# Attention and mixture-of-experts block in fp32 on one core: later loads of x, earlier copies of the values, regrouped scatters, a split tile, and sums of two chunks on GpSimd

**Profile.** One profiled execution on the slowest core, in us unless ns is written; L12 is line 12 of the kernel. 1 busy time (PEld: TensorE's weight loads), 2 busy tenths in 40 slices (PEclk: granted clock), 3 DMA queues, 4 the chain that ended last, 5 costly groups with the idle time before them and its releaser, 6 DMA issues. The chain is left out here.

```text
span 487.0 us, 11749 instructions
## 1 busy us (share of the span) xinstructions
PE 467.3 (96%) x3498; PEld 439.1 (90%) x3498; DVE 367.6 (75%) x1270; ACT 324.5 (67%) x809; POOL 245.1 (50%) x230
## 2 busy tenths in 40 slices
PE   8699999999999999999999999999989999999993
PEld 5699998999999999999999998888889999999992
DVE  5799999787786678686569599658857678866745
ACT  5788886877667677667677765668446565665522
POOL 1787886436232246435454226412876566566612
PEclk9999999999999999999999999999999999999998
DMA  8468660999400000000265645550176656765472
GB/s 243 124 207 258 203 195 23 358 369 369 154 2 1 23 14 37 26 26 27 63 236 173 217 143 180 180 174 27 74 169 124 104 94 105 116 115 71 55 195 87
DMA packets 61677, 65.26 MB, mean 134 GB/s; under 512 B 4976, under 2 KB 56496, under 8 KB 61616
## 3 DMA queue, kind: packets, MB, share of 16 engines
q1 hardware_dynamic: 52880, 53.30, 34.4%
q0 software_dynamic: 7872, 10.49, 12.5%
q10 hardware_dynamic: 864, 0.72, 0.5%
HBM read 31.58 MB, written 32.92 MB: 132 GB/s over the span
## 5 line engine op out<-in xcount | busy, mean ns | idle before, releaser
L552 POOL TENSOR_TENSOR by_sin<-by_sin,rope_sin 128x512 f32<-128x512 f32 x64 | 82.9, 1295 | 145.0 <-ACT by_sin L696 137.8
L1447 PE MATMUL bank<-xT_parts,qk_h 128*128 128x256 f32 x504 | 98.3, 293 | 0.1
L696 ACT ACTIVATE by_sin<-bank 64x512 f32<-64x512 f32 x128 | 75.9, 593 | 29.0 <-PE bank L1447 25.8
L1669 PE MATMUL bank<-xgT,gu_now 128*128 128x128 f32 x752 | 92.2, 276 | 0.7 <-ACT xgT L696 0.5
L653 POOL DMA_INDIRECT sum_d<-y,xg x44 | 70.0, 1590 | 41.7 <-ACT y L824 24.7
L1669 PEld LDWEIGHTS bank<-xgT,gu_now 128*128 128x128 f32 x752 | 87.7, 192 | 2.2 <-issue 2.1
L1447 PEld LDWEIGHTS bank<-xT_parts,qk_h 128*128 128x128 f32 x504 | 78.0, 191 | 0.4 <-DVE qk_l L1188 0.3
L718 ACT ACTIVATE prob<-score,row_bias 128x128 f32<-128x128 f32 (+1 forms) x128 | 57.0, 447 | 31.2 <-DVE row_bias L1032 30.0
L1447 PE MATMUL bank<-xT_parts,qk_l 128*128 128x256 f32 x252 | 71.3, 283 | 0.0
L1447 PE MATMUL bank<-wv_h,xT_parts 128*128 128x256 f32 x256 | 66.8, 324 | 1.6 <-ACT V L696 1.6
L1032 DVE CUSTOM_DVE_ANT_0 score<-bank,mask 128x128 f32<-128x128 f32 (+1 forms) x128 | 40.4, 352 | 21.0 <-issue 20.9
(11 more groups left out here) (204 smaller groups left out, 1071.5 us busy)
## 6 DMA issues: line engine op xcount, KB each, us to landing
rows_d<-blank SPq DMA_DIRECT2D x32, 576.0 KB, 7.4
gu_w<-_L_ffn_gate_up_proj_dram SPq DMA_DIRECT2D x16, 512.0 KB
xg<-rows_d SPq DMA_DIRECT2D x47, 144.0 KB, 2.6
dn_w<-in_L_ffn_down_proj_dram SPq DMA_DIRECT2D x16, 256.0 KB
raw_qk<-in_L_attn_wq_dram SPq DMA_DIRECT2D x16, 128.0 KB, 3.6
raw_qk<-in_L_attn_wk_dram SPq DMA_DIRECT2D x16, 128.0 KB, 3.7
raw_v<-in_L_attn_wv_dram SPq DMA_DIRECT2D x8, 256.0 KB, 2.7
raw_o<-in_L_attn_wo_dram SPq DMA_DIRECT2D x16, 128.0 KB, 2.5
```

What stands on the lines that cost most here:

```text
L552: pool.tensor_tensor(v, v, rope_sin[:, :].unsqueeze(1).broadcast_to([P, 2, T]), ALU.mult).then_inc(pool_sin, 1)
L696: return sc.activation(out, in_, ACT.Copy)
L1447: m = pe.matmul(out, lhs, rhs, start=first and i == 0, stop=last and i == len(terms) - 1, skip_group_check=not (first and last))
L1669: m = pe.matmul(ps_gu[i][:, (2 * s + r) * P:(2 * s + r + 1) * P], gu_now[:, i % 2, k, s, r * P:(r + 1) * P], xgT[:, i % XT, k, :], start=( ...
```

**Old kernel.**

- time before, median of 3 runs: 489.53 us (489.26 to 490.0)
- profiled execution, its own time: 488.77 us
- its span: 487.0 us
- mean granted TensorE clock: 0.996
- PE busy: 467.3 us, 96% of the span
- DVE busy: 367.6 us, 75%
- ACT busy: 324.5 us, 67%
- POOL busy: 245.1 us, 50%

**Computes.**

```python
x = L0_attn_x                                   # (4, 256, 256) fp32
x = x + _layernorm(_L0_attn_ref(_layernorm(x), wq, wk, wv, wo))
x = x + _layernorm(_L0_ffn_ref(_layernorm(x), router_weight, router_bias, gate_up, gate_up_bias, down, down_bias))

# attention, 16 heads of 128, causal, rotary q and k
q = einsum('bim,mhd->bhid', x, wq); k = ...; v = ...
s = einsum('bhid,bhjd->bhij', rope(q) * mult, rope(k) * mult) - 1e30 * mask
o = einsum('bhij,bhjd->bhid', softmax(s), v)
r = einsum('bhid,hdm->bim', o, wo)

# feed-forward, 16 experts, the best 4 of each token
logits = x @ router_weight.T + router_bias
top_val, top_idx = top_k(logits, 4); top_val = softmax(top_val)
glu = min(gate, 7) * sigmoid(1.702 * min(gate, 7))
out = einsum('etd,edh->eth', (clip(up, -7, 7) + 1) * glu, down) + down_bias
out = (out * router_scores.T[:, :, None]).sum(axis=0)
```

**Patch.** Six places. (1) SP issues the loads of x of batches 1 to 3 behind the loads of the weights of heads 5, 7 and 9, where they stood among the first loads; the statistics and normalisation of batch 3's x move from slot 12 to slot 28, and the order of the norms follows. (2) VectorE's rounding of the first output weights, high_o(0), moves behind rotate(2). (3) ScalarE copies the values of a pair of heads at the end of the odd slot, ahead of that slot's exponential, where it copied them at the top of the next slot. (4) GpSimd issues the last scatters in groups of three with the shifts of x between and behind them. (5) At the tenth tile ScalarE takes gelu(8) ahead of its placing of weights, TensorE's filling products go from 5 to 2, and tile 10 is turned between the two halves of tile 9's gate_up. (6) At the end GpSimd adds the two sums of chunks 1 and 2, so that TensorE adds one operand for them instead of two; TensorE's order there changes, and VectorE takes the statistics of chunk 3 ahead of the first finish.

```diff
--- before.py
+++ after.py
@@ -255,6 +255,7 @@
         pool_v = sem("pool_v")
         pool_o = sem("pool_o")
         pool_blank = sem("pool_blank")
+        pool_two = [sem(f"pool_two{u}") for u in range(3)]
         pool_table = sem("pool_table")
         pool_x = sem("pool_x")
 
@@ -332,7 +333,7 @@
         pe_gu = sem("pe_gu")
         pe_y = sem("pe_y")
 
-        NORMS = ([("x", u) for u in range(1, B)] + [n for u in range(B) for n in (("a", u), ("b", u))]
+        NORMS = ([("x", 1), ("x", 2), ("a", 0), ("b", 0), ("x", 3)] + [n for u in range(1, B) for n in (("a", u), ("b", u))]
                  + [("moe", u) for u in range(B)])
         APPLIED = [n for n in NORMS if n[0] != "a"]
 
@@ -348,7 +349,7 @@
 
         DVE_HEADS, DVE_PAIRS = 4, 1
 
-        X_SLOTS = (5, 10, 12)
+        X_SLOTS = (5, 10, H + 12)
 
         def qk_split(eng, h):
 
@@ -402,10 +403,7 @@
             load_v(0)
             load_qk(2)
             load_o(0)
-            load_x(1)
             load_o(1)
-            load_x(2)
-            load_x(3)
 
             def load_gu(e):
                 sp.dma_start(gu_w[:, e, :, :], gu_rows[e]).then_inc(dma_gu, 16)
@@ -432,6 +430,8 @@
                     sp.dma_start(rb[:, :], rb_d.unsqueeze(0).broadcast_to([P, E])).then_inc(dma_small, 16)
                     sp.dma_start(gub_rows[:, :], gub_d.rearrange("e (r c) -> (e r) c", r=2)).then_inc(dma_small, 16)
                     sp.dma_start(dnb[:, :], dnb_d).then_inc(dma_small, 16)
+                if h in (5, 7, 9):
+                    load_x((h - 3) // 2)
                 if h % 2 == 0 and h >= 6:
                     v_split(sp, h // 2 - 2)
                     load_v(h // 2 - 1)
@@ -614,8 +614,8 @@
                         low_v(h // 2 + 2)
                     if h + 1 < H:
                         low_o(h + 1)
-                    if h in X_SLOTS:
-                        power("x", X_SLOTS.index(h) + 1)
+                if n in X_SLOTS:
+                    power("x", X_SLOTS.index(n) + 1)
                 if b == 1:
                     if h == 2:
                         pool.wait_ge(dma_mask, 16)
@@ -665,15 +665,15 @@
             may_scatter(B - 1)
             scatter(6, 0)
             scatter(6, 1)
+            scatter(6, 2)
             shift_x(0)
-            scatter(6, 2)
             scatter(6, 3)
-            shift_x(1)
             scatter(7, 0)
             scatter(7, 1)
-            shift_x(2)
+            shift_x(1)
             scatter(7, 2)
             scatter(7, 3)
+            shift_x(2)
             shift_x(3)
             pool.wait_ge(dma_start, 16 * (B - 1))
             add_rows(0)
@@ -685,6 +685,12 @@
             pool.wait_ge(dma_start, 16 * B)
             for i in range(EARLY, LAST):
                 add_rows(i)
+
+            for u in (1, 2):
+                pool.wait_ge(dma_first[u], 16)
+                pool.wait_ge(dma_second[u], 16)
+                tiles = slice(2 * u, 2 * u + 2)
+                pool.tensor_tensor(sum_a[:, tiles, :], sum_a[:, tiles, :], sum_b[:, tiles, :], ALU.add).then_inc(pool_two[u], 1)
 
             for u in range(4):
                 root("moe", u)
@@ -856,8 +862,6 @@
             high_qk(5)
             for n in range(SLOTS - 3):
                 b, h = n // H, n % H
-                if n % 2 == 0 and n:
-                    values(n // 2)
                 if n + LEAD < SLOTS:
                     swap(n + LEAD)
                 probT_out(n)
@@ -866,8 +870,8 @@
                         high_qk(h + 6)
                     if h % 2 == 0 and h // 2 + 2 < H // 2:
                         high_v(h // 2 + 2)
-                    if h - 1 in X_SLOTS:
-                        normalise("x", X_SLOTS.index(h - 1) + 1, xn, x)
+                if n - 1 in X_SLOTS:
+                    normalise("x", X_SLOTS.index(n - 1) + 1, xn, x)
                 if b < B - 1 and h == 9:
                     xT_high(b + 1)
                 if b >= 1:
@@ -885,6 +889,8 @@
                         routeT_out(b - 1)
                     if h == (13 if b < B - 1 else 11):
                         start_out(b - 1)
+                if n % 2 == 1:
+                    values(n // 2 + 1)
                 if n + 2 < SLOTS:
                     softmax_exp(n + 2)
                 oT_high(n)
@@ -942,9 +948,9 @@
             gelu(7)
             weigh(6, experts[6])
             sc.wait_ge(dve_table, 1)
+            gelu(8)
             experts[EARLY] = place_gu(EARLY)
             weigh(7, experts[7])
-            gelu(8)
             xgT_out(EARLY)
             weigh(8, experts[8])
             for i in range(EARLY, TILE_MAX + 2):
@@ -965,6 +971,8 @@
                 sc.wait_ge(pe_sum, u + 1)
                 if u == 0:
                     sc.wait_ge(dve_two, 1)
+                elif u < 3:
+                    sc.wait_ge(pool_two[u], 1)
                 for i in range(2):
                     sc.activation(sum_b[:, 2 * u + i, :], ps_sum[u][:, i * M:(i + 1) * M], ACT.Identity,
                                   bias=minus_mean[:, 2 * n + i:2 * n + i + 1]).then_inc(act_moe, 1)
@@ -1270,11 +1278,11 @@
             rotate(1)
             dve.wait_ge(dma_mask, 16)
             row_max(0)
-            high_o(0)
             cosine(2)
             row_max(1)
             normalise_prob(0)
             rotate(2)
+            high_o(0)
             cosine(3)
             normalise_prob(1)
             rotate(3)
@@ -1287,12 +1295,12 @@
                 if b == 0:
                     if h + 1 < H:
                         high_o(h + 1)
-                    if h in X_SLOTS:
-                        u = X_SLOTS.index(h) + 1
-                        dve.wait_ge(dma_x[u], 16)
-                        row_stats(x, "x", u)
                     if h == 5:
                         small_tables()
+                if n in X_SLOTS:
+                    u = X_SLOTS.index(n) + 1
+                    dve.wait_ge(dma_x[u], 16)
+                    row_stats(x, "x", u)
                 if b >= 1:
                     if h == 1:
                         attn_stats(b - 1)
@@ -1431,8 +1439,8 @@
             moe_stats(0)
             moe_stats(1)
             moe_stats(2)
+            moe_stats(3)
             finish(0)
-            moe_stats(3)
             finish(1)
             finish(2)
             finish(3)
@@ -1790,12 +1798,13 @@
             down(7)
 
             pe.wait_ge(dve_table, 1)
-            keep_busy(ident[:, :], ones[:, :], 5, bank[6])
+            keep_busy(ident[:, :], ones[:, :], 2, bank[6])
             down(8)
             turn_tile(EARLY)
             keep_busy(ident[:, :], ones[:, :], 3, bank[6])
-            gate_up(EARLY)
+            gate_up(EARLY, [0])
             turn_tile(EARLY + 1)
+            gate_up(EARLY, [1])
             for i in range(EARLY + 1, TILE_MAX + 2):
                 if i + 1 < TILE_MAX:
                     turn_tile(i + 1)
@@ -1821,16 +1830,22 @@
                 return m
 
             pe.wait_ge(act_xgT, TILE_MAX)
-            for j in range(LATE):
+            for j in range(LATE - 1):
                 for u in range(4):
                     add_late(u, j, first=j == 0)
+            for u in range(3):
+                add_late(u, LATE - 1)
             pe.wait_ge(dve_two, 1)
             add_sum(0, sum_a, last=True).then_inc(pe_sum, 1)
-            for u in range(1, 4):
-                pe.wait_ge(dma_first[u], 16)
-                add_sum(u, sum_a)
-                pe.wait_ge(dma_second[u], 16)
-                add_sum(u, sum_b, last=True).then_inc(pe_sum, 1)
+            add_late(3, LATE - 1)
+            pe.wait_ge(pool_two[1], 1)
+            add_sum(1, sum_a, last=True).then_inc(pe_sum, 1)
+            pe.wait_ge(dma_first[3], 16)
+            add_sum(3, sum_a)
+            pe.wait_ge(pool_two[2], 1)
+            add_sum(2, sum_a, last=True).then_inc(pe_sum, 1)
+            pe.wait_ge(dma_second[3], 16)
+            add_sum(3, sum_b, last=True).then_inc(pe_sum, 1)
 
 
 # ---- launch: one core; inputs and outputs as the reference has them ----
```

**After the run.** Change in run time: -0.9%.

| | before | after |
|---|---|---|
| median | 489.39 us | 485.4 us |
| lowest to highest | 488.98 to 490.0 us | 484.35 to 485.62 us |
| profiled execution, its own time | 488.77 us | 485.5 us |
| its span | 487.0 us | 483.4 us |
| mean granted TensorE clock | 0.996 | 0.992 |

The ratio after to before is 0.991, with a 95% interval from 0.9894 to 0.9926: faster by 0.9%, some 4 us.

What follows compares the result with a forecast made beforehand. TensorE was taken to bound the kernel, busy 467.3 of 487.0 us. Head 2.3, attention 1.5, tenth tile 1.2 and tail 0.5 sum to 5.5 us: 489.5 becomes 484.0 us, range 481.0 to 487.2.

Steps and rivals of the forecast that it cites:

- head: First 30 us: waits for head 3's weights and the first turned probabilities shrink; up to 3.3 us, 2.3 kept.
- attention: Attention slots: batch 3's statistics leave crowded slot 12, and earlier copies of the values aim at 1.6 us; 1.5 kept.
- tenth tile: Tile 8's down product about 0.8 us forward, turning tile 10 between the halves removes 0.46 us; 1.2 kept.
- tail: End: TensorE saves two additions of about 0.86 us, but VectorE limits, gaining some 0.6 us; 0.5 kept.
- A reserve: Head: of up to 3.3 us only 2.3 kept, as VectorE is 96% busy from 20 to 40 us.
- slot 12: Attention: batch 3's statistics leave this crowded slot, whose waits are 0.5 us and small ones behind it.
- The feared price: 31 odd slots: values' copy delays exponential and output copy 0.2 to 0.3 us; TensorE pays 6 to 9 us; slower 0.06.
- The second step: Tenth tile: turning tile 10 between the halves removes 0.46 us.

**Why the prediction was right in its sum and wrong in two of its terms.**

The prediction was 484.0 us from four terms: head 2.3, attention 1.5, tenth tile 1.2, tail 0.5. Measured were 485.4 us, inside the range of 481.0 to 487.2. That the sum lay so near is in part luck: the tenth tile gave 1.2 us less than forecast and the tail 1.2 us more, for reasons that have nothing to do with each other.

**The main cause of the 4 us** is three gains of like size: the loads of x out of the way of head 3's weights, the copies of the values that TensorE no longer waits for, and a tail whose last GpSimd instruction comes earlier. Alone, the change at the head took the kernel from 489.5 to 487.07 us, the new tail to 487.97 us, the earlier copies of the values to 487.61 us, and the new tenth tile to 489.64 us, no gain. By the ratios the four alone give 1.7, 1.4, 2.0 and 0.0 us, together 5.1 us, and the whole gives 4.4 us, a difference that their intervals, of 0.12 to 0.19% to each side, allow.

**Head, forecast 2.3 us, right in mechanism and nearly in size.** The step: two loads of x stood ahead of head 3's weights, ScalarE waited 2.07 us for them, TensorE 1.59 us ahead of the first scores. With only the loads moved the kernel took 487.71 us (ratio 0.9969, or 1.5 us) and ran 1.9 us ahead from slot 9 on; with VectorE's order and batch 3's statistics changed as well it was 2.0 us ahead (ratio 0.9965, 1.7 us), which the intervals do not tell from the loads alone. The forecast also named VectorE's rounding of 1.43 us ahead of the first probabilities. With the loads moved and the rounding in its old place it took 0.29 us, and the wait of 1.75 us shrank to 0.48 us. So this gain came with the loads too, 1.14 of its 1.27 us through the shorter rounding; what moving the rounding itself is worth was not shown. A reserve was needed, as the wait on the copied probabilities behind them grew from 0.17 to 0.81 us; that VectorE's load is the reason was not tested. The size is not firm: at slot 16 three profiles with the same code up to there were 1.95, 2.20 and 3.41 us ahead, and of the ten executions with the change at the head alone four took 488.5 to 489.6 us. From slot 8 to slot 11 the first of the three lost 1.0 us and the third gained 0.75 us, all with a granted clock of 1.00 from 33 to 60 us. What decides that was not found.

**Attention, forecast 1.5 us, right for the copies, wrong for slot 12.** The three waits on the copy of V, 1.6 us in all, vanished, and with this edit alone the lead grew by 0.6, 0.5 and 0.2 us at just these three places, near slots 28, 44 and 60, by 1.26 us in all. The waits of 0.5 and 0.3 us that the forecast tied to batch 3's statistics at slot 12 stayed: 0.6 and 0.3 us at 73.81 and 76.73 us of the kernel after. What stands ahead of them in VectorE's list are the statistics of batch 2, which stay at slot 10: VectorE runs these from 71.28 to 72.5 us, then a pass of 0.68 us over the turned x, and the row maximum that TensorE waits for comes right behind, at 73.02 us. In the kernel before they began at 73.22 us and the wait stood at 75.75 us, while batch 3's, at 81.98 us, had no wait of TensorE behind them. The lead did not change at slot 12 or slot 28 whether batch 3's statistics were moved or not. No run took batch 2's away from their place. The feared price, an exponential held up by the copy and paid in each odd slot, did not show: with the copies alone the lead changed by under 0.05 us from slot 29 to slot 43.

**The clock, in no term.** In the profiled execution of the kernel after, TensorE's granted clock fell near 300 us. The windows:

```profile
300.00:303.00 3.00, 2.53 (x10) 2.02 (x11) 2.83 (x12) 1.27 (x6) 2.53 (x3) 0.81 0.10 40
303.00:306.00 3.00, 3.00 (x18) 3.00 (x18) 1.48 (x5) 0.94 (x4) 0.43 (x1) 0.62 0.15 58
```

For a part of these 6 us the clock stood at 1.2 GHz instead of 2.4: the 12 products of q and k that take about 1.5 us between 305.4 and 306.9 us in the kernel before took 2.7 us. The lead over the kernel before fell from 3.21 to 1.67 us across this place. Ahead of it TensorE had waited 0.56 us for the routing copy and had run products of 16 rows. Later profiles bound this: two kernels with the same attention code, of which one differs from the kernel after only in the order of tile 8's gates and one only in the order of the last statistics, showed no fall and kept their lead (3.44 to 3.43 us, 4.70 to 4.70 us), while the kernel with the copies of the values alone showed a fall at 21 to 27 us. So one and the same code had the fall and had it not, and it is no fixed price of the change; how often it comes was not measured, and what decides it was not found. The Trainium skill (TensorE: Matmul & The Clock Gate, What's actually happening) says that the gate's measure of activity runs on its own time and does not start with the kernel, so that the point of a change varies; this case's traces agree so far as one and the same code had the fall and had it not. Without it this one execution would have taken about 484.0 us, which is 485.5 less 1.5 and is worked out, not measured. It does not explain why the median lies above the forecast: the other three executions of this kernel, with a mean granted clock of 0.995 to 0.997 where this one had 0.992, took 485.62, 484.35 and 485.31 us.

**Tenth tile, forecast 1.2 us, wrong: it gave nothing.** With this part alone the kernel took 489.64 us against 489.5; in its profile the stage gained 0.3 us, in that of the whole it lost 0.1. The step: gelu ahead of the placing of weights brings the down product of tile 8 forward by 0.8 us. ScalarE did its part. But VectorE's copy of tile 9's weights, which stands ahead of tile 8's gates, took 1.23 us instead of 0.43. The first two rows are the kernel before, the others the kernel after:

```profile
351.90 1.64 POOL L653 DMA_INDIRECT sum_d<-y,xg  x1 [0.17 <-issue]
352.18 0.43 DVE L1204 COPY gu_now<-gu_w 128x512 f32 x1 [0.40 <-issue]
...
349.97 1.64 POOL L653 DMA_INDIRECT sum_d<-y,xg  x1 [0.17 <-issue]
350.31 1.23 DVE L1212 COPY gu_now<-gu_w 128x512 f32 x1 [0.36 <-issue]
...
353.22 1.13 PE L1696 MATMUL bank<-dn_w,act 128*128 x4 [1.46 <-DVE act L1238]
```

With the new tenth tile alone the copy began at the same 352.18 us as in the kernel before, and tile 8's gates came 0.80 us later, at 353.32 instead of 352.52 us. TensorE's wait grew from 0.79 to 1.46 us in place of the filling products. The copy is long beside GpSimd: it took 0.43 us where it began 0.28 us behind the start of GpSimd's first indirect add, and 1.22 to 1.23 us where it began 0.34 us behind it. With the regrouped scatters that add stood 0.06 us earlier against the copy. The next such copy of VectorE, begun 0.64 to 0.66 us behind the second add, took 1.10 to 1.11 us in three kernels, and 0.43 us in a fourth, where it began 0.26 us behind it. The Trainium skill (SBUF — State Buffer, Who interferes with whom) says that VectorE in its two-port mode and GpSimd lock each other out for a whole instruction and that the order of issue decides; the longer lengths agree with a hold, the order of the starts alone does not explain those of 0.43 us, as the add had begun first there too, and no run here separates a lock from another cause. With the gates put ahead of the copy TensorE's wait fell to 0.22 us and the stage gained 0.75 us: that is the proof that the copy held it. The second step, 0.46 us saved by turning tile 10 between tile 9's halves, came true one tile long: tile 10's wait went, and tile 11 then waited 0.56 us for VectorE's copy of its weights, which queues behind tile 9's gates, and these come only when tile 9's second half is done. Loads of tile 9 did go out 3.0 us earlier, 1.1 us more than the lead, and that bought nothing, since they had not set the start.

**Tail, forecast 0.5 us, measured 1.7 us, wrong: the sum was taken at the wrong end.** The step: VectorE is the limit from the third statistics to its last finish. That is so. From the third statistics to the last output's issue the kernel took 5.60 us before and 5.60 after. But the outputs do not set the end. GpSimd's last instruction is the root of chunk 3, and its closing drain lasts 5.95 us in every one of the profiles and begins with that root. The last root, the last output's issue and the closing rows (the duration in ns three times in a row and then the start twice), of the kernel before:

```profile
480.81 0.93 POOL L524 TENSOR_TENSOR rstd<-var_eps,minus_half 128x2 f32<-128x2 f32 x1 [1.02 <-DVE var_eps L1001]
483.19 0.37 ACTq L975 DMA_DIRECT2D out_dram<-sum_b  x1
...
L51 POOLq DRAIN  x1: 5955/5955/5955, 480.8 to 480.8; - x1
...
L51 SPq DRAIN  x1: 7/7/7, 485.5 to 485.5; - x1
```

Of the kernel after, with the third statistics first:

```profile
474.83 0.77 DVE L1003 BATCH_NORM_STATS2 stats<-bank 128x6 f32<-128x256 f32 x2 [0.23 <-PE bank L1828]
...
477.25 0.92 POOL L524 TENSOR_TENSOR rstd<-var_eps,minus_half 128x2 f32<-128x2 f32 x1 [0.46 <-DVE var_eps L1009]
480.43 0.36 ACTq L983 DMA_DIRECT2D out_dram<-sum_b  x1
...
L51 POOLq DRAIN  x1: 5955/5955/5955, 477.2 to 477.2; - x1
...
L51 SPq DRAIN  x1: 7/7/7, 482.8 to 482.8; - x1
```

Before, the drain ended at 486.8 us and the span at 487.0, while SP, with all outputs landed, had been ready at 485.5. After, 483.2 and 483.4 us against 482.8. So one part that paid is the plain swap of two calls: with the statistics of chunk 3 ahead of the first finish, which takes 0.88 us, the last root comes 2.42 us behind the third statistics instead of 3.22. With the swap alone put back into the kernel after, the way from the third statistics to the end grew from 8.57 to 9.34 us, with the last output where it was. The other part, 0.86 us, is what the third statistics gained on the last tile (477.59 to 474.83 us is 2.76, less the lead of 1.90); ahead of these statistics TensorE adds four operands there instead of five, at about 0.86 us for each, as GpSimd adds two pairs. The forecast had this part at 0.6 us. It was not run by itself, and it depends on when the sums land: VectorE's sum of chunk 0 began 6.24, 6.75, 7.23 and 7.45 us behind the last gelu in the four profiles with the new tail (6.71 us in the kernel before), and the part was 0.86, 0.63, 0.13 and -0.07 us in just this order. In the last of these, the new tail alone, TensorE waited 0.65 us for that sum.

**What to carry to other kernels.**

Find out what the end of the span really hangs on: look at each engine's closing row, since an engine that only computes a small thing late can end last. Ahead of taking a wait out, ask which instruction of every engine of the chain stands in front; the next one in VectorE's list took the whole gain here, and moving one call more was worth 0.8 us. When a run is to clear an instruction of blame, look at how long it took in that run, and not only at whether it is still there: the rounding in its old place had shrunk from 1.43 to 0.29 us. Loads that nobody needs for 40 us belong behind the first ones that somebody waits for.

**What the runs showed of the hardware that was not expected.**

- GpSimd's closing drain took 5.95 us in each of the nine profiles, from 5953 to 5955 ns, begins as its last instruction starts, and the span ended about 0.2 us behind it. The view of waits puts SP's last wait down to TensorE (1.4 us before, 0.6 after), whose own drain had ended over 6 us before, at 479.3 and 475.7 us.
- VectorE's copy of tile 9's weights, 128x512 fp32 within SBUF, took 0.43 us or 1.22 to 1.23 us, for a shift of 0.06 us against GpSimd. VectorE's rounding of 128x256 took 1.43 us where it began together with a product of GpSimd, and 0.29 us where it began as one ended.
- The granted clock fell to its lower level for a few us amid TensorE's work in two of nine profiles, at 21 to 27 us and at 300 to 306 us, with no such fall in other profiles that have the same code there.
